# A recurrent block with experts on one core: where one quad's inverse roots are computed, the order of the first two FFN steps, and tile pairs in the output stage

## The chip, the cores and the metric

One core of one Trainium2 chip. The time is that of one launch in microseconds, the median of the runs shown. TensorE, VectorE, ScalarE and GpSimd each work through an instruction queue of their own in program order, and wait for each other by semaphores. SyncE issues loads and stores, and GpSimd the indirect ones.

## The reference, cut to what matters

x is (16, 512, 128) in float32: 16 sequences of 512 tokens.

```python
xn = layernorm(x)
u = rmsnorm(xn) * ssm_norm_w;  Bu = u @ B_w.T          # 32 states
h[t] = sigmoid(log_lambda) * h[t-1] + Bu[t]            # scan over the 512 tokens
x1 = xn + h @ C_w.T + D_skip * u
z = rmsnorm(x1) * ffn_norm_w
s = x1 + (silu(z @ w1.T) * (z @ w3.T)) @ w2.T          # FFN of width 344
probs = softmax(xn @ Wg); two of 8 experts a token, their weights normed to 1
moe = sum over the two experts e of weight * (relu(xn @ W1[e] + b1[e]) @ W2[e] + b2[e])
out = x + s * silu(moe)
```

## The kernel before, in words

Tokens lie on the 128 partitions. A sequence (group g, 0 to 15) is four tiles of 128 tokens, and four sequences are a quad (k, 0 to 3) with 16 tiles. Everything per token that is small (variances, roots, q) is one [128, 16] column block a quad.

For each quad VectorE takes statistics (`stats`, L700), then `norm_factors` (L707 to L719) makes the mean and two variances. GpSimd computes two inverse roots by `pow` with exponent -0.5: `a_pow` (L329, then the small product `shift`, L331) and `rstd_pow` (L336). `norm_scales` (L341 to L345) makes `q` and `rrms` of them. ScalarE makes the normed tiles from a_all and shift (`u_tiles`, L511; half of quad 0's on VectorE). TensorE transposes them (`u_transpose`, L1094) and multiplies by the input weights (`in_product`, L1105). ScalarE copies the result out (`in_copy`), and VectorE picks the two experts (`route`, `route_gap` L766 to L774, `route_hot` L779 to L784).

The scan is one VectorE instruction a quad (`scan`, L845). `state_output` (L1123) multiplies by C, four times a quad, and VectorE's `residual` (L853) adds each to what `v_tiles` on GpSimd (L353, L356) has put there. `v_tiles` reads the normed tiles and q. ScalarE squares the sum (`square`, L542), GpSimd scales, takes a pow, and multiplies (`z_scale_factor`, L377, L379; `z_scale`, L389): that is z, which TensorE transposes (`z_transpose`, L1142). ScalarE and VectorE split it into a high and a low part (`z_high`, `z_low`).

The main loop has 16 steps, i = 0 to 15, one FFN group each. A step has three hidden chunks (`hidden`, L1081 to L1083), each with a `silu` on ScalarE and a `gate_value` product on VectorE (L870), and the second product of the group before (`ffn_product`, L1168), which `second_residual` adds (L878). A hidden chunk waits for the gate product two chunks back. Between them stands the front work of quad 1 in steps 0 and 1, quad 2 in steps 2 and 3, quad 3 in steps 4 and 5, in an order written out by hand for each engine. It counts tokens per expert pair (`rank_products`, `rank_rows` L792 to L794, `page_counting`), gives each token a place (`places`), and carries the counts on (`next_pages`, L831 to L838). GpSimd scatters each finished row to its place in a DRAM table (`scatter`, L404).

The table has 91 slot tiles of 128 rows, each with one pair of experts. After the FFN they are read back into a ring of 16 tiles (`load_slots`, `load_sums` on SyncE, which wait until the row of the ring 16 tiles back is stored). For each tile TensorE does the two experts' products (L1263, L1275); VectorE has a weighted bias in two operations (`bias_first` L1032, `bias_second` L1037), and two weighted sums (`add_low` L1043, `add_high` L1048); ScalarE a silu for two tiles at once; GpSimd multiplies by s (`gated`, L473); VectorE adds x (`add_x`, L1053); GpSimd stores by an indirect DMA (`store`, L477). Gating runs a few tiles ahead of its store: 4 up to tile 19, then 1.

```python
for t in range(SLOT_TILES + 4):
    if t < SLOT_TILES:
        gated(t)
    for u in range(SLOT_TILES):
        if t == u + (4 if u < LONG_LAG else 1):
            store(u)
```

## Time and profile before

| | us |
|---|---|
| median of 3 runs (lowest, highest) | 409.13 (408.21, 410.67) |
| the profiled execution | 410.14 |
| its span | 408.4 |
| TensorE busy | 354.3 (87%) |
| GpSimd busy | 304.6 (75%) |
| VectorE busy | 286.2 (70%) |
| ScalarE busy | 235.1 (58%) |

The span is from the first to the last instruction of that one execution; what lies around it is in the execution's time. Busy shares are means over parts with different limits.

### The profile page before, as it was taken

What the parts mean: (1) busy time and instruction counts of PE and PEld (TensorE: products, weight loads), DVE (VectorE), ACT (ScalarE), POOL (GpSimd) and SP (SyncE); (2) the same over time, 40 slices, a digit from 0 to 9 for tenths busy, and PEclk for the clock granted to TensorE, in tenths of its full rate; (3) what the DMA queues carried; (4) which work ended last, traced back from release to release, by engine and by line L of the source; (5) the groups of instructions that cost most, each with busy time, mean ns of one, the idle gap of its engine ahead of it and who ended that gap; (6) DMA issues with size and microseconds to landing.
All of it is one profiled execution on the core that took longest, in us unless ns stands there. A gap on an engine that the chain in (4) does not pass through costs nothing.

```text
span 408.4 us, 9441 instructions
## 1 busy us (share of the span) xinstructions
PE 354.3 (87%) x2604; PEld 323.0 (79%) x2604; DVE 286.2 (70%) x1022; ACT 235.1 (58%) x679; POOL 304.6 (75%) x402
## 2 busy tenths in 40 slices
PE   0584796998998999999999999999999999999900
PEld 0571685787786878889889999999999999999900
DVE  4749579789776885864535776758888878878810
ACT  1532751863766246333337787777787787787600
POOL 3879749598889777787775577678878787787880
PEclk9999598999999999999999999999999999999965
DMA  7889999960230334453473455547645544542000
GB/s 194 219 233 327 349 350 362 356 189 22 98 121 0 113 144 159 157 191 141 152 229 115 107 133 143 141 106 191 163 133 139 160 133 122 130 115 70 3 0 0
DMA packets 59019, 63.38 MB, mean 155 GB/s; under 512 B 7698, under 2 KB 53998, under 8 KB 58967
## 3 DMA queue, kind: packets, MB, share of 16 engines
q1 hardware_dynamic: 50088, 44.76, 38.5%
q0 software_dynamic: 7392, 17.80, 12.0%
q8 instruction: 23, 0.38, 0.4%
q10 hardware_dynamic: 1488, 0.22, 0.3%
q14 instruction: 28, 0.23, 0.2%
HBM read 26.79 MB, written 37.71 MB: 158 GB/s over the span
## 4 chain that ended last, share of the span: by engine, by line
PE 53%; POOL 21%; issue 10%; DVE 7%; DMA 3%; SPq 1%; ACT 1%; POOLq 0%; DVEq 0%; ACTq 0%
PE hid L1263 17%; PE ffn L1275 9%; PE state L1275 9%; POOL slots L404 7%; PE ffn L1168 4%; POOL out_dram L477 2%; PE hid L1081 2%; POOL rows L353 2%; PE hid L1082 2%; PE hid L1083 2%; DMA gate<-in_L_attn_w_dram 1%; POOL a_all L329 1%; POOL rstd L336 1%; POOL rz L379 1%; PE inp L1253 1%
## 5 line engine op out<-in xcount | busy, mean ns | idle before, releaser
L477 POOL DMA_INDIRECT out_dram<-rows x91 | 92.5, 1016 | 32.3 <-issue 20.4
L1263 PE MATMUL hid<-x_T,W_pair 128*128 128x128 f32 x728 | 96.0, 275 | 0.0
L1263 PEld LDWEIGHTS hid<-x_T,W_pair 128*128 128x128 f32 x728 | 88.4, 192 | 0.0
L404 POOL DMA_INDIRECT slots<-rows,place_i x52 | 53.1, 1021 | 16.1 <-issue 15.3
L644 ACT ACTIVATE W_pair<-W_all 128x256 f32 x182 | 64.8, 408 | 0.0
L660 ACT ACTIVATE hid_T<-hid 128x512 f32<-128x512 f32 x91 | 54.3, 597 | 15.9 <-PE hid L1263 15.9
L556 ACT ACTIVATE gate<-hid 128x512 f32<-128x512 f32 (+1 forms) x48 | 28.1, 593 | 47.7 <-PE hid L1083 47.6
L473 POOL TENSOR_TENSOR rows<-rows 128x128 f32<-128x128 f32 x91 | 43.0, 473 | 10.2 <-ACT rows L664 4.3
L1275 PE MATMUL state<-W_all,hid_T 128*128 x368 | 48.8, 276 | 0.0
L1275 PE MATMUL ffn<-W_all,hid_T 128*128 x360 | 47.7, 275 | 0.6 <-DVE rows L1048 0.6
L1168 PE MATMUL ffn<-w2T,gate 128*128 128x128 f32 x372 | 47.7, 279 | 0.0
L1168 PEld LDWEIGHTS ffn<-w2T,gate 128*128 128x128 f32 x372 | 46.2, 196 | 1.2
L1275 PEld LDWEIGHTS state<-W_all,hid_T 128*128 128x128 f32 x368 | 44.8, 192 | 0.1
L1275 PEld LDWEIGHTS ffn<-W_all,hid_T 128*128 128x128 f32 x360 | 43.8, 192 | 0.8 <-issue 0.8
L870 DVE TENSOR_TENSOR gate<-hid,gate 128x512 f32<-128x512 f32 (+1 forms) x48 | 32.2, 684 | 15.2 <-PE hid L1083 12.3
L1032 DVE TENSOR_SCALAR rows<-W_row,rows 128x128 f32 x91 | 35.1, 386 | 4.2 <-DVE rows L1053 2.6
L1053 DVE TENSOR_TENSOR rows<-rows 128x128 f32<-128x128 f32 x91 | 29.5, 327 | 9.4 <-POOL rows L473 9.4
L1037 DVE SCALAR_TENSOR_TENSOR rows<-W_row,rows 128x128 f32<-128x128 f32 x91 | 34.7, 382 | 0.5 <-DVE rows L1032 0.2
L1043 DVE SCALAR_TENSOR_TENSOR rows<-state,rows 128x128 f32<-128x128 f32 x46 | 16.1, 349 | 23.6 <-PE state L1275 23.5
L1081 PE MATMUL hid<-z_hi,w1T_hi 128*128 128x512 f32 (+1 forms) x48 | 25.0, 520 | 3.8 <-DVE gate L870 3.5
L549 ACT ACTIVATE z_hi<-turn 128x512 fp32r<-128x512 f32 x16 | 9.5, 596 | 27.3 <-PE turn L1142 27.1
L511 ACT ACTIVATE rows<-rows,shift,a_all 128x128 f32<-128x128 f32 x56 | 22.4, 482 | 0.0
(192 smaller groups left out, 710.9 us busy)
## 6 DMA issues: line engine op xcount, KB each, us to landing
slots<-pad_row SPq DMA_DIRECT2D x7, 2535.0 KB, 24.2
rows<-slots SPq DMA_DIRECT2D x91, 130.0 KB, 2.3
rows<-slots SPq DMA_DIRECT2D x91, 65.0 KB, 2.2
rows<-in_L_attn_x_dram SPq DMA_DIRECT2D x16, 256.0 KB, 6.7
out_dram<-rows POOLq DMA_INDIRECT x91, 2.8
W_all<-in_L_ffn_W_dram SPq DMA_DIRECT2D x2, 512.0 KB, 7.8
W_row<-in_L_ffn_W_dram SPq DMA_DIRECT2D x2, 512.0 KB, 11.5
slots<-rows,place_i POOLq DMA_INDIRECT x64, 2.8
```

Of the source, the lines that this page charges most:

```text
L404: nc.gpsimd.indirect_dma_start(slots.ap(), bass.IndirectOffsetOnAxis(ap=place_i[:, t:t + 1], axis=0), rows[:, t, :], None).then_inc(scatte ...
L473: nc.gpsimd.tensor_tensor(gated_of(t), row_of(t)[:, S0:S0 + D], silu_of(t), ALU.mult).then_inc(gated_done, 1)
L477: nc.gpsimd.indirect_dma_start(out_rows, bass.IndirectOffsetOnAxis(ap=row_of(t)[:, TOKEN:TOKEN + 1].bitcast(U32), axis=0), out_of(t), None ...
L644: made = nc.scalar.activation(W1_pair[t % W1_RING][:, k], W1_all[:, bass.ds(of[k], 1), :].rearrange("p o h -> p (o h)"), ACT.Copy)
L660: nc.scalar.activation(hid_T[t % 2][:], wide[t % 4][:], ACT.Relu).then_inc(relu_done, 1)
L870: nc.vector.tensor_tensor(gate[n % GATES][0:k, :], hid[n % 2 * 2 + 1][0:k, :], gate[n % GATES][0:k, :], ALU.mult).then_inc(gv_done, 1)
L1032: nc.vector.tensor_scalar(bias_of(t), b2_all[:, bass.ds(of[0], 1), :].rearrange("p o d -> p (o d)"), row_of(t)[:, S_LO:S_LO + 1], None, AL ...
L1037: nc.vector.scalar_tensor_tensor(bias_of(t), b2_all[:, bass.ds(of[1], 1), :].rearrange("p o d -> p (o d)"), row_of(t)[:, S_HI:S_HI + 1], b ...
L1081: pe.matmul(out_ap, w_hi, v_hi, start=True, stop=False)
L1168: made = pe.matmul(bank[:, j * D:(j + 1) * D], gate[n % GATES][0:k, of], w2T[0:k, f, :], start=(f == 0), stop=(f == FC - 1))
L1263: made = pe.matmul(wide[t % 4][:, c * P:(c + 1) * P], W[:, c * P:(c + 1) * P], x_T[:, t % 4, :], start=True, stop=True)
L1275: made = pe.matmul(moe[t % 2][:, k * D:(k + 1) * D], hid_T[t % 2][:, (k * HC + c) * P:(k * HC + c + 1) * P], W, start=(c == 0), stop=(c == ...
```

## The change

1. Quad 1's two inverse roots no longer come from GpSimd's pow. The two variances and the two roots lie side by side, and `norm_roots` on VectorE computes both in one [128, 2, 16] operand: a guess from the bits, three Newton rounds of three operations, then shift. It stands with `norm_factors(1)` ahead of the first scan.
2. The order of steps 0 and 1 is changed on all four engines. Transposes and products of groups 4 and 5 go ahead of the loop; two of GpSimd's `v_tiles` go ahead of the first z; quad 0's row ends go behind the second z; quad 3's pow block moves from step 1 to step 2. On VectorE the scan of a later quad goes ahead of the step's first gate product, and quad 1's into step 0; three stats and quad 3's factors move into steps 0 to 2.
3. In the slot stage gating and adding x work on two tiles at once. The last five pairs are gated by VectorE. Adding x now waits for the store 16 tiles back, and out tiles are stored in pairs.

The core of the diff (renamed index helpers and the last small waits are left out):

```diff
@@ -40,6 +40,8 @@
+TILE_PAIRS = (SLOT_TILES + 1) // 2
+POOL_GATED = TILE_PAIRS - 5
@@ -97,9 +99,10 @@
-        minus_mean, var_eps, var_rms = sb("minus_mean", [P, TILES]), sb("var_eps", [P, TILES]), sb("var_rms", [P, TILES])
-        a_all, rstd = sb("a_all", [P, TILES]), sb("rstd", [P, TILES])
-        t1, t2, newton = sb("t1", [P, QT]), sb("t2", [P, QT]), sb("newton", [P, QT])
+        minus_mean, variances, roots = sb("minus_mean", [P, TILES]), sb("variances", [P, 2, TILES]), sb("roots", [P, 2, TILES])
+        var_rms, var_eps = variances[:, 0], variances[:, 1]
+        a_all, rstd = roots[:, 0], roots[:, 1]
+        t1, t2, newton = sb("t1", [P, QT]), sb("t2", [P, QT]), sb("newton", [P, 2 * QT])
@@ -154,16 +157,27 @@
+        def pair_rows(p, ring):
+            at = ring * RING + 2 * p % RING
+            return rows[:, at:at + len(pair_tiles(p)), :]
+        def gated_of(p):
+            return pair_rows(p, 2)[:, :, 0:D]
...
@@ -327,7 +341,7 @@
                 nc.gpsimd.tensor_tensor(a_all[:, of], var_rms[:, of], minus_half[:], ALU.pow).then_inc(a_done, 1)
-                pool.wait_ge(a_done, k + 1)
+                pool.wait_ge(a_done, max(k, 1))
                 nc.gpsimd.tensor_tensor(shift[:, of], minus_mean[:, of], a_all[:, of], ALU.mult).then_inc(shift_done, 1)
@@ -337,7 +351,10 @@
                 of = tiles_of(k)
-                pool.wait_ge(rstd_done, k + 1)
+                if k == 1:
+                    pool.wait_ge(roots_step, ROOT_STEPS)
+                else:
+                    pool.wait_ge(rstd_done, max(k, 1))
                 nc.gpsimd.tensor_tensor(t1[:], var_eps[:, of], rstd[:, of], ALU.mult)
@@ -429,20 +446,24 @@
                 v_tiles(g)
-            a_pow(1)
-            rstd_pow(1)
             norm_scales(1)
-            row_ends(0)
+            for g in range(4, 6):
+                v_tiles(g)
             for g in range(2):
...
                 z_scale(g)
+            row_ends(0)
             for i in range(B):
...
                 odd = i % 2 == 1 and quad < QUADS
-                if even:
+                if even and i:
                     for g in range(4 * quad, 4 * quad + 2):
                         v_tiles(g)
+                if i == 2:
+                    a_pow(3)
+                    rstd_pow(3)
+                    norm_scales(3)
                 if i + 2 < POOL_ZS:
@@ -453,10 +474,6 @@
                     norm_scales(2)
-                if i == 1:
-                    a_pow(3)
-                    rstd_pow(3)
-                    norm_scales(3)
                 if odd:
@@ -467,23 +484,25 @@
 
-            def gated(t):
-                pool.wait_ge(sums_loaded[t % RING], 16 * (t // RING + 2))
-                pool.wait_ge(silu_done, t // 2 + 1)
-                nc.gpsimd.tensor_tensor(gated_of(t), row_of(t)[:, S0:S0 + D], silu_of(t), ALU.mult).then_inc(gated_done, 1)
+            def gated(p):
+                for t in pair_tiles(p):
+                    pool.wait_ge(sums_loaded[t % RING], 16 * (t // RING + 2))
+                pool.wait_ge(silu_done, p + 1)
+                nc.gpsimd.tensor_tensor(gated_of(p), sums_of(p), silus_of(p), ALU.mult).then_inc(gated_done, 1)
 
             def store(t):
-                pool.wait_ge(out_done, t + 1)
+                pool.wait_ge(out_done, t // 2 + 1)
                 nc.gpsimd.indirect_dma_start(
...
 
-            for t in range(SLOT_TILES + 4):
-                if t < SLOT_TILES:
-                    gated(t)
-                for u in range(SLOT_TILES):
-                    if t == u + (4 if u < LONG_LAG else 1):
-                        store(u)
+            for p in range(TILE_PAIRS + 2):
+                if p < POOL_GATED:
+                    gated(p)
+                for of in range(TILE_PAIRS):
+                    if p == of + (2 if of < LONG_LAG // 2 else 1):
+                        for t in pair_tiles(of):
+                            store(t)
             for i in range(RING):
@@ -505,7 +524,10 @@
             def u_tiles(g):
-                act.wait_ge(shift_done, g // 4 + 1)
+                if g // 4 == 1:
+                    act.wait_ge(shift_dve, 1)
+                else:
+                    act.wait_ge(shift_done, max(g // 4, 1))
                 for j in range(TT // 2 if g < 4 else TT):
@@ -582,22 +604,26 @@
             made.then_inc(w2T_done, 1)
-            gap_to_tanh(0)
+            u_tiles(4)
+            u_tiles(5)
             square(0)
             square(1)
+            gap_to_tanh(0)
+            u_T_copy(4)
             z_high(0)
-            u_tiles(4)
-            u_tiles(5)
+            u_T_copy(5)
+            in_copy(4)
+            u_tiles(6)
             z_high(1)
-            u_tiles(6)
-            u_tiles(7)
             for i in range(B):
...
                 silu(3 * i)
+                if i == 0:
+                    u_tiles(7)
                 silu(3 * i + 1)
-                if even:
+                if even and i:
                     u_T_copy(4 * quad)
@@ -719,6 +745,15 @@
 
+            def norm_roots():
+                of = tiles_of(1)
+                dve.wait_ge(var_done, 2)
+                root_guess(roots[:, :, of], variances[:, :, of], roots_step)
+                for r in range(ROOT_ROUNDS):
+                    root_round(roots[:, :, of], variances[:, :, of], newton[:].rearrange("p (i t) -> p i t", i=2), roots_step, 1 + 3 * r)
+                dve.wait_ge(roots_step, ROOT_STEPS)
+                nc.vector.tensor_tensor(shift[:, of], minus_mean[:, of], a_all[:, of], ALU.mult).then_inc(shift_dve, 1)
+
@@ -937,39 +972,40 @@
             route(1)
+            norm_factors(1)
+            norm_roots()
             scan(0)
-            norm_factors(1)
             route(2)
             residual(0, 0)
+            residual(0, 1)
             route(3)
-            residual(0, 1)
-            route_gap(0)
             residual(0, 2)
             residual(0, 3)
+            route_gap(0)
             route_hot(0)
...
             stats(10)
+            z_low(0)
             stats(11)
             norm_factors(2)
-            z_low(0)
-            stats(12)
-            stats(13)
+            route(4)
             z_low(1)
-            stats(14)
-            stats(15)
             for i in range(B):
...
                 last = i % 2 == 0 and 2 <= i <= 2 * (QUADS - 1)
+                if odd and i > 1:
+                    scan(quad)
+                if i != 1:
+                    gate_value(3 * i)
                 if odd:
                     route_hot(quad)
-                    scan(quad)
-                gate_value(3 * i)
                 if last:
...
                 if i == 0:
+                    stats(12)
                     rank_rows(0)
@@ -977,11 +1013,14 @@
                     late_z_round(i // 9, 0)
+                if i == 2:
+                    stats(15)
+                    norm_factors(3)
                 if last:
...
                         next_pages(quad - 1)
-                if even:
+                if even and i:
                     route(4 * quad)
@@ -990,21 +1029,29 @@
                 if i == 0:
+                    gate_value(2)
                     places(0)
+                    scan(1)
                     next_pages(0)
+                    gate_value(3)
                 if even:
                     route(4 * quad + 1)
+                if i == 1:
+                    stats(13)
                 if odd:
...
                     late_z_round(i // 9, 1)
-                gate_value(3 * i + 2)
+                if i:
+                    gate_value(3 * i + 2)
                 if i == 6 or i == 9:
...
                     route(4 * quad + 2)
+                if i == 1:
+                    stats(14)
                 if odd:
@@ -1012,8 +1059,6 @@
                     route_gap(quad)
-                if i == 0:
-                    norm_factors(3)
                 if i == 6:
@@ -1048,9 +1093,19 @@
 
-            def add_x(t):
-                dve.wait_ge(gated_done, t + 1)
-                nc.vector.tensor_tensor(out_of(t), gated_of(t), row_of(t)[:, X0:X0 + D], ALU.add).then_inc(out_done, 1)
+            def add_x(p):
+                if p < POOL_GATED:
+                    dve.wait_ge(gated_done, p + 1)
+                else:
+                    for t in pair_tiles(p):
+                        dve.wait_ge(sums_loaded[t % RING], 16 * (t // RING + 2))
+                    dve.wait_ge(silu_done, p + 1)
+                    nc.vector.tensor_tensor(gated_of(p), sums_of(p), silus_of(p), ALU.mult).then_inc(last_gated, 1)
+                    dve.wait_ge(last_gated, p - POOL_GATED + 1)
+                for t in pair_tiles(p):
+                    if t >= RING:
+                        dve.wait_ge(stored[t % RING], 16 * (t // RING))
+                nc.vector.tensor_tensor(outs_of(p), gated_of(p), x_of(p), ALU.add).then_inc(out_done, 1)
 
@@ -1071,9 +1126,9 @@
                     add_high(t)
-                for u in range(SLOT_TILES):
-                    if t == u + (6 if u < LONG_LAG else 4):
-                        add_x(u)
+                for p in range(TILE_PAIRS):
+                    if t == 2 * p + (3 if p >= POOL_GATED else 4) + min(3, max(0, LONG_LAG // 2 - p)):
+                        add_x(p)
 
@@ -1201,26 +1256,30 @@
                 state_output(0, j)
+            u_transpose(4)
+            u_transpose(5)
             z_transpose(0)
-            z_transpose(1)
+            in_product(4)
             for i in range(B):
...
                 hidden(i, 0)
+                if i == 0:
+                    z_transpose(1)
                 if last:
...
                 hidden(i, 1)
-                if even:
+                if even and i:
                     u_transpose(4 * quad)
...
                     ffn_product(i - 1, range(0, TT // 2))
-                if even:
+                if even and i:
                     u_transpose(4 * quad + 1)
...
                 if i >= 1 and i + 1 < B:
```

## Rows read from the trace of the kernel before

**Rows 1.** The page: the chain that ended last, share of the span by engine.
```profile
PE 53%; POOL 21%; issue 10%; DVE 7%; DMA 3%; SPq 1%; ACT 1%; POOLq 0%; DVEq 0%; ACTq 0%
```
**Rows 2.** Waits of TensorE, 28 to 212 us: waiter, releaser, total us, times, longest.
```profile
PE turn L1142 <- POOL z L389: 6.4, 1, 6.4
PE hid L1081 <- DVE gate L870: 3.5, 1, 3.5
PE state L1123 <- DVE hs L845: 3.0, 2, 1.6
```
**Rows 3.** Waits of GpSimd, 28 to 212 us.
```profile
POOL msq L377 <- ACT squares L542: 10.5, 2, 6.0
POOL slots L404 <- DVE rows L878: 0.7, 1, 0.7
```
**Rows 4.** Timeline of GpSimd, 27 to 42: start, us, instruction, idle before and releaser.
```profile
27.16 1.28 POOL L356 TENSOR_TENSOR rows<-rows 128x512 f32<-128x512 f32 x1
30.90 2.91 POOL L329 TENSOR_TENSOR a_all<-var_rms,minus_half 128x16 f32<-128x16 f32 x1 [2.47 <-DVE var_rms L719]
40.70 1.04 POOL L389 TENSOR_TENSOR z<-rows,rz 128x512 f32<-128x512 f32 x1
```
**Rows 5.** Timeline of VectorE, 24 to 37 us.
```profile
24.12 0.16 DVE L761 FIND_INDEX8 top_i<-top,logits 128x8 uint32<-128x8 f32 x1
28.57 1.22 DVE L845 TENSOR_TENSOR_SCAN hs<-lam,state 128x512 f32<-128x512 f32 x1 [4.28 <-PE state L1112]
30.59 0.17 DVE L719 TENSOR_SCALAR var_rms<-var 128x16 f32<-128x16 f32 x1
35.56 0.68 DVE L853 TENSOR_TENSOR rows<-turn,rows 128x512 f32<-128x512 f32 x1
```
**Rows 6.** Timelines of GpSimd and of VectorE, 95 to 99 us.
```profile
95.06 1.31 POOL L356 TENSOR_TENSOR rows<-rows 128x512 f32<-128x512 f32 x1
...
95.25 1.16 DVE L771 TENSOR_TENSOR gap_q<-gap,q 128x16 f32<-128x16 f32 x1
```
**Rows 7.** Timeline of VectorE, 140 to 141 us: Newton's rounds of another root.
```profile
140.32 0.17 DVE L729 SCALAR_TENSOR_TENSOR newton<-newton,rz 128x16 f32<-128x16 f32 x1
140.53 0.17 DVE L731 SCALAR_TENSOR_TENSOR rz<-newton,rz 128x16 f32<-128x16 f32 x1
```
**Rows 8.** Timeline of TensorE, 41 to 46 us.
```profile
41.88 1.09 PE L1142 MATMUL turn<-ident,z 128*128 128x128 f32 x4 [6.38 <-POOL z L389]
...
45.15 0.78 PE L1081 MATMUL hid<-z_hi,w1T_hi 128*128 128x512 f32 x1
```
**Rows 9.** Window: length, busy us (instructions) of PE, PEld, DVE, ACT, POOL, clock.
```profile
44.00:46.00 2.00, 1.62 (x6) 1.52 (x7) 1.88 (x9) 2.00 (x6) 0.87 (x2) 0.50 1.07 362
```
**Rows 10.** Timeline of VectorE in steps 0 and 1, 53 to 76 us.
```profile
53.18 0.18 DVE L792 TENSOR_TENSOR carry<-carry,ffn 128x28 f32<-128x28 f32 x1 [1.74 <-PE ffn L1131]
...
62.97 1.22 DVE L838 SCALAR_TENSOR_TENSOR from_row<-last_end,free 128x28 f32<-128x28 f32 x1
...
68.06 0.17 DVE L771 TENSOR_TENSOR gap_q<-gap,q 128x16 f32<-128x16 f32 x1
...
73.15 0.69 DVE L853 TENSOR_TENSOR rows<-state,rows 128x512 f32<-128x512 f32 x1
```
**Rows 11.** Timeline of GpSimd, 75 to 76 us: group 3's z.
```profile
75.62 0.19 POOL L377 TENSOR_SCALAR msq<-square_of 128x4 f32<-128x4 f32 x1 [4.49 <-ACT squares L542]
```
**Rows 12.** A window of the slot phase; the page's group of the gating.
```profile
320.00:384.00 64.00, 64.00 (x576) 64.00 (x575) 51.11 (x170) 50.71 (x136) 50.23 (x69) 1.00 0.41 106
...
L473 POOL TENSOR_TENSOR rows<-rows 128x128 f32<-128x128 f32 x91 | 43.0, 473 | 10.2 <-ACT rows L664 4.3
```
**Rows 13.** Timelines of TensorE, VectorE and GpSimd at the end.
```profile
386.65 1.15 PE L1275 MATMUL state<-W_all,hid_T 128*128 x8
...
387.34 0.34 DVE L1048 SCALAR_TENSOR_TENSOR rows<-ffn,rows 128x128 f32<-128x128 f32 x1
...
396.89 0.97 POOL L477 DMA_INDIRECT out_dram<-rows  x1 [0.30 <-issue]
```

More of the change, by code:

```diff
@@ L155, in moe_of, with sums_of, x_of, outs_of @@
             return rows[:, 2 * RING + t % RING, D:2 * D]
-        def silu_of(t):
-            return rows[:, 2 * RING + t % RING, 2 * D:3 * D]
-        def gated_of(t):
-            return bias_of(t)
-        def both_of(p):
-            at = 2 * RING + 2 * p % RING
-            tiles = slice(at, at + len(pair_tiles(p)))
-            return rows[:, tiles, D:2 * D], rows[:, tiles, 2 * D:3 * D]
+        def pair_rows(p, ring):
+            at = ring * RING + 2 * p % RING
+            return rows[:, at:at + len(pair_tiles(p)), :]
+        def sums_of(p):
+            return pair_rows(p, 0)[:, :, S0:S0 + D]
+        def x_of(p):
+            return pair_rows(p, 0)[:, :, X0:X0 + D]
+        def outs_of(p):
+            return pair_rows(p, 1)[:, :, 2 * D:3 * D]
+        def gated_of(p):
+            return pair_rows(p, 2)[:, :, 0:D]
+        def moes_of(p):
+            return pair_rows(p, 2)[:, :, D:2 * D]
+        def silus_of(p):
+            return pair_rows(p, 2)[:, :, 2 * D:3 * D]
         def pair_tiles(p):
@@ L196, in build @@
         bu_t, hs_done = sem("bu_t"), sem("hs_done")
-        late_step = sem("late_step")
+        late_step, roots_step, shift_dve = sem("late_step"), sem("roots_step"), sem("shift_dve")
         rank_mm, rank_read, lean_step = sem("rank_mm"), sem("rank_read"), sem("lean_step")
@@ L663, in moe_silu @@
                 act.wait_ge(moe_done, pair_tiles(p)[-1] + 1)
-                nc.scalar.activation(both_of(p)[1], both_of(p)[0], ACT.Silu).then_inc(silu_done, 1)
+                nc.scalar.activation(silus_of(p), moes_of(p), ACT.Silu).then_inc(silu_done, 1)
             act.wait_ge(b1_loaded, 16)
@@ L741, in late_z_round @@
                 of = tiles_of(2 + k)
-                root_round(rz[:, of], msq[:, of], newton[:], late_step, (ROOT_STEPS + 1) * k + 2 + 3 * r)
+                root_round(rz[:, of], msq[:, of], newton[:, 0:QT], late_step, (ROOT_STEPS + 1) * k + 2 + 3 * r)
             def u_tiles(g):
@@ L1030, in bias_first @@
                 if t >= RING:
-                    dve.wait_ge(out_done, t - RING + 1)
+                    dve.wait_ge(out_done, (t - RING) // 2 + 1)
                 nc.vector.tensor_scalar(bias_of(t), b2_all[:, bass.ds(of[0], 1), :].rearrange("p o d -> p (o d)"),
```

2 lines of the change are left out of this document (1 added, 1 removed).

## The prediction, made before the changed kernel ran

> **What bounds the kernel now.** I read the chain of waits first, then what TensorE and GpSimd waited for between 28 and 212 us, then the timelines of single engines there, then windows of the slot phase and the timelines of its end. The chain [rows 1] gives TensorE 53% and GpSimd 21% of the span. The span has three parts.
>
> Until about 77 us nothing is steady. TensorE's largest wait after the first scan is 6.4 us for GpSimd's first z; a second of 3.5 us is for VectorE's gate product [rows 2]. GpSimd itself waited 10.5 us for ScalarE's squares, 4.49 of them ahead of the z at 75.62 [rows 3, 11]. From there to 210 us TensorE and GpSimd are both nearly full: GpSimd waits for VectorE only 0.7 us at its scatters [rows 3]. So a gain counts only if both engines get it. In the slot phase TensorE is busy 64.00 of 64.00 us, GpSimd 50.23, VectorE 51.11 [rows 12]: TensorE sets the pace, and what is done by pairs on the others isn't on the path. After TensorE's last product (386.65 + 1.15 = 387.80) the last store starts at 396.89 [rows 13]: 9.1 us in which GpSimd works off gatings and stores one by one. Those 9.1 us and the part before 77 us are where the change can act.
>
> **Step 1, the roots on VectorE.** Two pows and shift leave GpSimd, where a_all starts at 30.90 and takes 2.91 [rows 4]; the second pow is of one form with it. VectorE gets a guess, nine operations of Newton's rounds, and shift. A dependent operation of this kind starts 0.21 us after the one before (140.32, 140.53) and takes 0.17 [rows 7]. The factors of the quad take from the scan's end, about 29.7, to 30.59 + 0.17 = 30.76, 1.0 us [rows 5]. Undisturbed: 1.0 + 0.2 + 9 x 0.21 + 0.2 = 3.3 us. VectorE is free from 24.12 + 0.16 = 24.28 and the scan starts at 28.57, after 4.28 us idle [rows 5], so it would end at 27.6 and be hidden by TensorE's and ScalarE's work that the scan waits for.
>
> But the cover isn't empty. GpSimd multiplies v tiles until 27.16 + 1.28 = 28.44 [rows 4], and where VectorE's operation with two SBUF inputs meets such a product it stands still: the 16-element gap_q at 95.25 takes 1.16 us, to 96.41, next to GpSimd's product of 95.06 to 96.37 [rows 6], against 0.17 at 68.06 [rows 10]. Five operations of the factors and the nine of the rounds have two such inputs. In the four GpSimd instructions that are left at 24.28, I count the three sums through the first opening (none waits for another), then one dependent operation for each opening: gap_square, var, and the first Newton product at about 28.5. That count is mine; no row shows a chain like it. Eight operations at 0.21 and shift are left: end at 28.5 + 1.7 + 0.2 = 30.4. The scan is 1.9 us late. Bounds: 0 (no blocking at all), and 2.6 (guess and eps terms blocked too). I take 1.9, since the row at 95.25 is of the same kind of operation beside the same product.
>
> The Trainium skill (SBUF — State Buffer, Who interferes with whom) has a rule that speaks against this placement: a VectorE instruction with two SBUF inputs and a GpSimd instruction that reads SBUF exclude each other for a whole instruction. The row at 95.25 agrees, with 1.16 us; without the rule the scan would stay at 28.57.
>
> **Step 2, up to the first hidden product.** The last residual starts at 35.56 and takes 0.68 [rows 5]; it moves by 1.9, less 0.3 because a route no longer stands ahead of its neighbour: ends at 37.85. Behind it come ScalarE's square, 0.5 by its timeline, and GpSimd's scale, pow and z, which end at 40.70 + 1.04 = 41.74 now [rows 4], 2.4 us after their start. GpSimd no longer has pows there: q is done at 31.3, and the v tiles of two groups (u from ScalarE at 32.3; four products of 1.04 and 1.28, 4.7 us) by 37.1, so it waits for the square: z at 37.85 + 0.6 + 2.4 = 40.9, 0.8 us earlier. With the pows' 6 us gone, the residuals and squares are late next. TensorE now runs two transposes of u ahead, z's transpose at 41.1 instead of 41.88 [rows 8], and one input product (1.7 us at the low clock) while z_hi and z_lo are made. The first hidden product starts at 44.0 instead of 45.15 [rows 8]: 1.15 us gained. The granted clock there is 0.50, the 1.2 GHz level, after a wait of 6.4 us [rows 9, 2]; the new transposes fill only 2 to 3 us of it. I keep the low clock. If it were high, the twelve hidden products of the first two chunks, 0.43 apart now by TensorE's timeline, would take half, 2.5 us less.
>
> **Step 3, first two FFN steps.** The second z transpose moves behind the first hidden chunk (+0.9), one u transpose out of it (-0.4): rank products end at 52.5 instead of 53.18, where VectorE takes them up [rows 10]: 0.7 us gained. From there to the quad's gap_q at 68.06 VectorE works almost without a pause, 14.9 us [rows 10]. The new order takes out one route (1.0), puts in a scan (1.2) and a gate product (0.6), and next_pages falls beside GpSimd's pow instead of its tile products: its last two long operations, 0.96 and 1.22, go to 0.2 each (the 1.22 is in [rows 10]), -1.4 when something of it stays. So gap_q comes at 52.5 + 14.9 - 1.0 + 1.2 + 0.6 - 1.4 = 66.8. TensorE's wait of 3.5 us [rows 2] goes, since the third gate product no longer stands behind places and routes, but what is late next is this queue on VectorE: the wait moves behind the step's last hidden chunk, to the residual. That residual starts at 73.15 [rows 10], 5.1 us behind gap_q; factors (1.0), scan (1.1) and a gate product (0.6) are no longer between: 66.8 + 5.1 - 2.7 = 69.2, 3.9 us gained. The two stats moved into this step (0.85 each) stand where VectorE waits for TensorE (0.9 and 1.1 us), and cost nothing; without that cover 1.7.
>
> For GpSimd: tanh after gap_q at 67.0, then, by ScalarE's timeline, u tiles 1.6, silu 0.6, square 1.2: its z starts at 70.5 instead of 75.62 [rows 11], 5.1 us. Its work after that is the same, but the last pow block (quad 3) waits for factors that now stand in step 2 of the FFN, behind a residual, two gate products and a stats: about 80.7, while z, row ends and two groups' v tiles (2.4 + 1.5 + 4.7) end at 79.1. That costs 1.6 and leaves 3.5. TensorE has 3.9, but the later v tiles and scatters tie it to GpSimd. I take 3.5 at the start of the slot phase. Bounds: 1.0 (the factors in step 2 are blocked beside v tiles as in step 1, 2 us, and TensorE, idle near 67 us, falls to the low clock once more), and 7.2 (step 1 unblocked, 1.9, and 1.8 of the clock's 2.5).
>
> **Step 4, pairs.** GpSimd had two gatings at 0.47 [rows 12] and two stores a pair; now one gating of 256 elements. By 0.47 at 128 and 1.28 at 512 [rows 12, 4] that is 0.74 by interpolation, 0.2 less a pair; TensorE's pace hides it. Bounds of the gating: 0.47 and 1.28. TensorE takes 64.00 us for 576 matmuls and has 34 a pair: 3.78 us. On the path the gating is worth nothing either way as long as GpSimd's pair stays under that. The added waits (for both tiles' sums and a store 16 tiles back) stand on VectorE ahead of the pair's add; the store landed some 10 tiles before. The phase stays as it is.
>
> **Step 5, the end.** Pairs 41 to 45 are gated by VectorE. Tile 89 is summed at 387.34 + 0.34 [rows 13]; then gate and add of pair 43 with 0.1 between: 388.6. Each is taken at 0.42, between 0.17 for 16 elements and 0.69 for 512 [rows 10]. Five stores are left, at a distance of 0.97 + 0.30 = 1.27 to 1.35 when nothing stands between [rows 13]; the fifth starts at 388.7 + 4 x 1.35 = 394.1 instead of 396.89: 2.8 us gained. Pair 44 and tile 90 are ready at 390.1 and 390.7, ahead of their stores. Bounds: 1.5 (gate and add delay tile 90 and each store by 0.3) and 3.5.
>
> **The sum.** 3.5 + 2.8 = 6.3 us. The profiled execution took 410.14 us with a span of 408.4, so 403.8 and 402.1; it lay 1.0 above the median of the runs, 409.13, and from that the time is 402.8.
>
> **Rivals.** (a) Unblocked: the Newton rounds slip between GpSimd's products and the clock is granted earlier. For it: GpSimd leaves an opening between any two products. Against it: 1.16 us at 95.25 [rows 6]. Worth 2 to 4 more: 399.8. (b) VectorE binds steps 0 to 2 and gives all of the FFN part back: for it, its 14.9 us without a pause [rows 10] and stats and factors moved into the loop; then only the end is left: 406.3. (c) The slot phase becomes GpSimd's, and the kernel slower than before. A pair costs it the gating and two stores at 1.27: from a gating of 1.24 the pair reaches 3.78, and GpSimd decides. At the upper bound, 1.28, and blocked for 0.3 each time by VectorE's two-input operations, the pair is 4.12, and 41 pairs add 0.34 x 41 = 13.9: 416.7. For it: rows 6, read the other way round. Against it: 50.23 of 64.00 busy [rows 12].
>
> **How the numbers follow.** Forecast 0.50, (a) 0.22, (b) 0.20, (c) 0.06, and 0.02 for the rest. A change of 0.5%, 2.0 us, is what a measurement can tell from none, so faster means below 407.1. All of the forecast and (a) and nearly two thirds of (b) are: 0.84; same is the remainder of (b) and the rest, 0.10; slower (c), 0.06. Range: the bounds, 1.0 to 7.2 and 1.5 to 3.5, give 398.4 to 406.6, which takes in (a) and most of (b); I take 398.5 to 406.8.
>
> **What would show it.** Step 1: STT and TT operations of about 1.1 us in the factors and rounds before 28.5, scan at 30.4; wrong if the scan stays at 28.6. Step 2: z at 40.9, hidden at 44.0, granted clock 0.5 there. Step 3: no wait before the second chunk of step 1, one before its residual, z at 70.5, GpSimd waiting for factors near 80. Step 4: TensorE busy without a gap, 3.78 a pair. Step 5: last store 6.3 us after the last product. The forecast is wrong if TensorE waits for VectorE beyond 77 us more than before, or GpSimd's store timeline trails in the slot phase.

## The result, and the profile after

| | median us (runs) | ratio to before, 95% interval | profiled execution, span |
|---|---|---|---|
| before | 409.75 (16) | | 410.14, 408.4 |
| changed | 407.02 (16), 405.38 to 408.87 | 0.9942 [0.9928, 0.9956] | 406.61, 404.7 |

The change gains 2.7 us where 6.3 were forecast: 0.2 us outside the range, and next to rival (b), 406.3. The gain predicted at the end came, and 1.2 us in the stage of the slots that were not forecast. The one in the FFN part was there up to 78 us and was gone at 131 us: the first slot product starts at 214.06 us, before at 214.03.

TensorE's waits between 28 and 212 us, the answer to [rows 2]. The first z costs 1.0 in place of 6.4 us and the wait of 3.5 us for a gate product is down to 1.0; above them stand four others now, 12.7 us in all, where the scan's (L880) was 3.0 before. All waits that this view lists add up to 18.0 us before and 17.9 now: the idle time moved and did not shrink.

```profile
PE state L1178 <- DVE rows L888: 3.8, 3, 1.7
PE state L1178 <- DVE hs L880: 3.6, 1, 3.6
PE state L1149 <- issue: 3.6, 2, 2.5
PE state L1149 <- ACT u_T L541: 1.7, 1, 1.7
...
PE turn L1197 <- POOL z L406: 1.0, 1, 1.0
PE hid L1136 <- DVE gate L905: 1.0, 1, 1.0
```

VectorE's timeline at the roots (L737 to L745 are the factors, L762 to L766 the rounds, L880 the scan), against [rows 5]:

```profile
25.05 1.14 DVE L737 SCALAR_TENSOR_TENSOR gap_square<-mean_gap 128x16 f32<-128x16 f32 x1
26.11 0.16 DVE L739 TENSOR_SCALAR minus_mean<-mean_sum 128x16 f32<-128x16 f32 x1
26.22 0.98 DVE L741 SCALAR_TENSOR_TENSOR var<-square_sum,gap_square 128x16 f32<-128x16 f32 x1
...
27.32 1.26 DVE L745 TENSOR_SCALAR variances<-var 128x16 f32<-128x16 f32 x1
28.61 0.18 DVE L758 TENSOR_SCALAR roots<-variances 128x32 int32<-128x32 int32 x1
...
30.96 1.21 DVE L880 TENSOR_TENSOR_SCAN hs<-lam,state 128x512 f32<-128x512 f32 x1
```

The scan starts 2.4 us later than before, and the first group gains in spite of it: z and the first hidden product on GpSimd's and TensorE's timelines, against [rows 4, 8].

```profile
40.51 1.04 POOL L406 TENSOR_TENSOR z<-rows,rz 128x512 f32<-128x512 f32 x1
...
41.70 0.73 PE L1197 MATMUL turn<-ident,z 128*128 128x128 f32 x4
...
43.84 0.80 PE L1136 MATMUL hid<-z_hi,w1T_hi 128*128 128x512 f32 x1
```

In steps 0 and 1 the gain grows: the residual of 73.15 [rows 10] starts at 70.00, and GpSimd's scale for the z of 75.62 [rows 11] at 71.28 after a wait of 4.73 for ScalarE's squares. TensorE ends the hidden chunk ahead of group 8's first u transpose at 78.8 (78.41 + 0.40) where before it was 82.2 (81.84 + 0.40): 3.4 us ahead. Then, on VectorE, on TensorE (this kernel, and the kernel before), and on GpSimd:

```profile
76.21 1.17 DVE L837 TENSOR_SCALAR count_i<-total_i 128x28 int32<-128x28 int32 x1
77.41 0.96 DVE L839 CAST pages_now<-count_i 128x28 f32<-128x28 int32 x1
...
78.63 1.17 DVE L844 TENSOR_TENSOR_SCAN page_ends<-ones,page_counts 128x29 f32<-128x29 f32 x1
...
80.55 0.68 DVE L888 TENSOR_TENSOR rows<-state,rows 128x512 f32<-128x512 f32 x1
...
83.56 0.17 DVE L745 TENSOR_SCALAR variances<-var 128x16 f32<-128x16 f32 x1
```
```profile
81.33 0.63 PE L1149 MATMUL state<-ident,rows 128*128 128x128 f32 x4 [2.52 <-issue]
```
```profile
82.08 0.61 PE L1094 MATMUL state<-ident,rows 128*128 128x128 f32 x4
```
```profile
74.94 1.04 POOL L370 TENSOR_TENSOR rows<-Dw_row,q 128x512 f32<-128x512 f32 x1
...
78.42 1.31 POOL L373 TENSOR_TENSOR rows<-rows 128x512 f32<-128x512 f32 x1
83.87 3.15 POOL L343 TENSOR_TENSOR roots<-variances,minus_half 128x16 f32<-128x16 f32 x1 [4.13 <-DVE variances L745]
```

Quad 1's page counting runs beside GpSimd's v products of 74.94 to 79.73, and three operations that take 0.2 elsewhere take 1.17, 0.96 and 1.17. The residual behind them comes late, and TensorE waits 2.52 us ahead of its transpose. The profile names no releaser for that wait. I take it for the residual, which ends at 80.55 + 0.68 = 81.23 and reads the buffer that the transpose overwrites. Of 3.4 us 0.75 are left (81.33; before, 82.08). GpSimd waits 4.13 us for the factors. Its last v products then end at 98.43, before at 98.74, and the rank products of quad 3 start at 131.90 (131.91).

The stage of the slots is shorter for two reasons, TensorE's windows first, of before and of after (length, busy us and instructions, clock, DMA share, GB/s):

```profile
274.00:304.00 30.00, 29.26 (x260) 1.00 0.61 164
```
```profile
274.00:304.00 30.00, 30.00 (x272) 1.00 0.59 158
```

And before, on VectorE and TensorE:

```profile
273.75 0.29 DVE L1053 TENSOR_TENSOR rows<-rows 128x128 f32<-128x128 f32 x1 [1.70 <-POOL rows L473]
```
```profile
275.38 1.15 PE L1275 MATMUL ffn<-W_all,hid_T 128*128 x8 [0.59 <-DVE rows L1048]
```

Before, TensorE lost 12 matmuls once: at 275.38 it waited 0.59 for a weighted sum, behind an add for which VectorE had waited 1.70 for a gating that stood behind two stores. Twelve matmuls are 1.3 us at 64.00 / 576 each [rows 12]. With pairs it doesn't stop there, and its last product ends at 385.44 + 1.15 = 386.59, 1.2 us earlier. After that, on GpSimd:

```profile
385.44 1.15 PE L1334 MATMUL state<-W_all,hid_T 128*128 x8
```
```profile
393.22 0.97 POOL L495 DMA_INDIRECT out_dram<-rows  x1 [0.31 <-issue]
```

The last store starts 6.63 us after the last product; before it was 9.09 [rows 13].

### The profile page after: what moved, and what is told of

Same layout as the page of the kernel before. It is cut to its first block, busy times and chain, and to the rows that moved or that the text cites. A ratio compares the mean times of both kernels' runs of the same rounds, so it can differ in the third digit from the quotient of the medians.

```text
span 404.7 us, 9351 instructions
## 1 busy us (share of the span) xinstructions
PE 354.5 (88%) x2604; PEld 323.0 (80%) x2604; DVE 297.1 (73%) x993; ACT 235.7 (58%) x679; POOL 290.8 (72%) x349
## 4 chain that ended last, share of the span: by engine, by line
PE 68%; DVE 9%; POOL 7%; issue 6%; DMA 3%; ACT 2%; SPq 2%; DVEq 0%; POOLq 0%; ACTq 0%
PE hid L1322 20%; PE state L1334 10%; PE ffn L1334 10%; PE ffn L1223 5%; POOL slots L421 4%; PE hid L1136 3%; PE hid L1137 3%; PE hid L1138 3%; PE inp L1160 3%; PE state L1178 3%; PE ffn L1186 2%; DMA gate<-in_L_attn_w_dram 2%; PE state L1149 1%; PE inp L1312 1%; PE turn L1312 1%
## 5 line engine op out<-in xcount | busy, mean ns | idle before, releaser
L495 POOL DMA_INDIRECT out_dram<-rows x91 | 91.0, 1000 | 32.3 <-issue 19.9
L491 POOL TENSOR_TENSOR rows<-rows 128x256 f32<-128x256 f32 x41 | 36.8, 898 | 14.3 <-ACT rows L690 10.3
L1077 DVE TENSOR_SCALAR rows<-W_row,rows 128x128 f32 x91 | 43.0, 472 | 5.7 <-issue 2.8
L1223 PE MATMUL ffn<-w2T,gate 128*128 128x128 f32 x372 | 46.4, 274 | 0.0
L1223 PEld LDWEIGHTS ffn<-w2T,gate 128*128 128x128 f32 x372 | 44.9, 191 | 1.2
L1082 DVE SCALAR_TENSOR_TENSOR rows<-W_row,rows 128x128 f32<-128x128 f32 x91 | 33.7, 371 | 0.3 <-DVE rows L1077 0.2
L533 ACT ACTIVATE rows<-rows,shift,roots 128x128 f32<-128x128 f32 x56 | 22.6, 485 | 3.1 <-DVE shift L755 3.1
L1108 DVE TENSOR_TENSOR rows<-rows 128x256 f32<-128x256 f32 (+1 forms) x46 | 22.4, 486 | 0.9 <-POOL rows L491 0.7
```

What stands on the lines that cost most here:

```text
L491: nc.gpsimd.tensor_tensor(gated_of(p), sums_of(p), silus_of(p), ALU.mult).then_inc(gated_done, 1)
L495: nc.gpsimd.indirect_dma_start(out_rows, bass.IndirectOffsetOnAxis(ap=row_of(t)[:, TOKEN:TOKEN + 1].bitcast(U32), axis=0), out_of(t), None ...
L1077: nc.vector.tensor_scalar(bias_of(t), b2_all[:, bass.ds(of[0], 1), :].rearrange("p o d -> p (o d)"), row_of(t)[:, S_LO:S_LO + 1], None, AL ...
L1082: nc.vector.scalar_tensor_tensor(bias_of(t), b2_all[:, bass.ds(of[1], 1), :].rearrange("p o d -> p (o d)"), row_of(t)[:, S_HI:S_HI + 1], b ...
L1223: made = pe.matmul(bank[:, j * D:(j + 1) * D], gate[n % GATES][0:k, of], w2T[0:k, f, :], start=(f == 0), stop=(f == FC - 1))
```

## The experiments

The kernels of one group ran on one chip with runs of the kernel before, and kernels of different groups are compared by their ratios. Every execution also has a mean granted clock: the changed kernel's six executions of clock 0.968 or more took 405.38 to 406.95, the ten of 0.959 to 0.964 took 406.70 to 408.87. So a kernel's median goes with how long TensorE was at its lower level, and one trace shows one case of it.

**slots_only and order_only: the change in two halves.** Each is the kernel before with one half of the diff.

> The kernel before with only the slot stage of the change (pairs, the last five gated by VectorE); roots and orders as before. Theory A (the FFN part of the change brings nothing, since the slot phase starts at 214.06 us after and 214.03 before): the whole gain is here, 2.5 to 3.7 us below the kernel before, 406.0 to 407.2; last store about 6.6 us after TensorE's last product instead of 9.1. Theory B (the FFN part brings 1 us or more in most executions, which one profile doesn't show): 1 to 1.7 us gained, 408.0 to 408.8.

> The kernel before with only the roots on VectorE and the new orders; slot stage as before. Theory A: same as before, 409.2 to 410.0, with TensorE about 3.4 us ahead at the last hidden chunk before 78.7 us, then a wait of about 2.5 us for the transpose of u, and the slot phase starting at 214.0. Theory B: 1 us or more below before.

Measured: slots_only 405.29 us, 0.9907 [0.9887, 0.9928]. order_only 410.58 us, 1.0034 [1.0016, 1.0053]. Their product, 0.9941, is the changed kernel's ratio. The stage of the slots is the whole gain, 3.9 us, a little more than the 2.5 to 3.7 of its expectation. The roots and the new orders cost 1.4 us in the median, which neither of order_only's theories had. In slots_only the stage takes 172.53 us and the last store starts 6.63 after the last product; in order_only 173.72 and 9.09, with the same 0.59 stop at 275.52.

The trace of order_only also loses what it had gained, but not as the changed kernel's does. On TensorE and GpSimd:

```profile
71.08 2.08 PE L1153 MATMUL state<-C_blocks,hs 128*128 128x512 f32 x2 [4.37 <-DVE rows L873]
```
```profile
84.58 3.15 POOL L330 TENSOR_TENSOR roots<-variances,minus_half 128x16 f32<-128x16 f32 x1 [4.58 <-DVE variances L730]
```

Of the three operations of page counting only the cast is long (1.14 us; the other two take 0.18 and 0.22). But TensorE's granted clock is 0.61 and 0.54 from 68 to 76 us, around its wait of 4.37, and the products that page counting waits for end 2.4 us later than in the changed kernel (73.35 + 3.30, for 71.91 + 2.30). The wait for the factors is the same in both, 4.58 and 4.13, and the first slot product starts at 214.17. So the stretched counting is not the only way to lose the gain: in this trace a low clock in step 1 stands in its place. That is one trace, and no run isolates the clock there.

**factors_early and pow_back: which wait gives the gain back.**

```diff
 factors_early (VectorE's order, on top of the change)
+            stats(13)                # behind the last route, ahead of z_low(1)
@@ step 0 @@
+                    stats(14)
@@ step 1 @@
-                    stats(13)
+                    stats(15)
-                    stats(14)
+                    norm_factors(3)
@@ step 2 @@
-                    stats(15)
-                    norm_factors(3)
 pow_back: the same, and GpSimd's a_pow(3), rstd_pow(3), norm_scales(3)
 in step 1, ahead of the v tiles, instead of in step 2
```

> The changed kernel, with quad 3's statistics and factors moved earlier on VectorE (stats 13 ahead of the second z_low, stats 14 beside stats 12, stats 15 and the factors into step 1); GpSimd's order unchanged, so page_counting of quad 1 still lies beside v tiles 8 and 9. Theory A (two causes: page_counting is stopped by the shared read port, and GpSimd waits 4.1 us for the factors): GpSimd's wait goes and its a_pow starts near 79.8 instead of 83.87, TensorE's wait of 2.5 us near 79 to 81 stays; 0.5 to 2.5 us below the changed kernel. Rival R (the FFN part is pinned later, between 84 and 134 us, by GpSimd's or TensorE's own work there): within 0.5 us of the changed kernel.

> The same as factors_early, and GpSimd's pow block of quad 3 back in step 1, behind group 3's z, as in the kernel before. Theory A: the pow (no product that holds the port) lies beside page_counting, which then takes 1.3 us instead of 4.0; TensorE's wait of 2.5 us near 79 us goes, GpSimd has no wait for factors, the slot phase starts 3 to 3.5 us earlier, near 210.8; 403.2 to 404.5 us. Rival R: the slot phase still starts at 213.5 to 214.1, 406.5 to 407.5 us.

Measured: factors_early 404.87, 0.9888 [0.9867, 0.9908]; pow_back 405.06, 0.9904 [0.9886, 0.9921]. Both are below the changed kernel, by 2.2 and 1.6 us, and not told apart from each other or from slots_only. The first is as expected; pow_back's median is above the 403.2 to 404.5 of its expectation. With GpSimd in its pow instead of its products, page counting isn't stretched (pow_back, VectorE and GpSimd):

```profile
76.96 0.18 DVE L837 TENSOR_SCALAR count_i<-total_i 128x28 int32<-128x28 int32 x1
77.18 0.18 DVE L839 CAST pages_now<-count_i 128x28 f32<-128x28 int32 x1
...
77.62 0.22 DVE L844 TENSOR_TENSOR_SCAN page_ends<-ones,page_counts 128x29 f32<-128x29 f32 x1
```
```profile
73.99 2.90 POOL L343 TENSOR_TENSOR roots<-variances,minus_half 128x16 f32<-128x16 f32 x1 [1.09 <-DVE variances L745]
```

In factors_early three operations of page counting still took about 1 us (1.15, 0.96 and 1.14, with the v products beside them; which ones are hit hangs on where they start), and the wait for the factors was gone: GpSimd's pow started at 80.35 in place of 83.87. But its trace shows no gain from that. TensorE waited 2.7 us ahead of its transposes, and its granted clock fell behind that wait, as it didn't in pow_back. Windows of factors_early and of pow_back:

```profile
84.00:88.00 4.00, 4.00 (x27) 0.68 0.95 318
```
```profile
84.00:88.00 4.00, 4.00 (x33) 1.00 0.93 293
```

The first slot product starts at 214.27 in factors_early, no earlier than the changed kernel's 214.06, and at 210.83 in pow_back. So with both causes undone the traces show the gain, and with the factors' wait alone undone they don't. In the medians it is the other way: the first edit gains 2.2 us and the second adds nothing to it. The profiled executions, 406.89 for factors_early (its highest) and 403.37 for pow_back (its lowest), show more difference than there is.

**roots_free: are the roots stretched by GpSimd's products?** v_tiles(2) and v_tiles(3) go behind norm_scales(1), that is, quad 1's.

```diff
-            for g in range(4):
+            for g in range(2):
@@ behind norm_scales(1) @@
-            for g in range(4, 6):
+            for g in range(2, 6):
```

> The changed kernel with GpSimd's v tiles of groups 2 and 3 moved behind norm_scales of quad 1, so that no product of GpSimd lies beside VectorE's factors and roots. Theory P (the shared read port is what stretched them): the factors' five two-input operations take 0.17 to 0.19 us each instead of up to 1.14, the shift ends near 27.8 instead of 31.03, and the scan starts at 28.7 instead of 30.96. The first residual then waits for v tiles at about 33.5 (34.47 before), so the end moves by less than 1 us. Rival Q (the operations are slow where they stand because 32-element operands or late statistics make them so): the scan still starts near 31.

Measured: 405.53, 0.9902 [0.9876, 0.9927]. VectorE's factors and scan:

```profile
24.39 0.17 DVE L737 SCALAR_TENSOR_TENSOR gap_square<-mean_gap 128x16 f32<-128x16 f32 x1
...
24.89 0.17 DVE L745 TENSOR_SCALAR variances<-var 128x16 f32<-128x16 f32 x1
...
28.36 1.22 DVE L880 TENSOR_TENSOR_SCAN hs<-lam,state 128x512 f32<-128x512 f32 x1 [0.85 <-PE state L1167]
...
32.99 0.69 DVE L888 TENSOR_TENSOR rows<-state,rows 128x512 f32<-128x512 f32 x1 [2.47 <-POOL rows L373]
```

With no product beside them the operations take 0.17, the roots are hidden, and the scan waits for TensorE as it did before the change. The first residual now waits 2.47 us for the v tiles that were moved, and of the 2.6 us gained at the scan 1.5 are left there (32.99, in the changed kernel 34.47), 1.4 at z (39.13, 40.51) and none at quad 1's rank products (71.51, 71.42). The median gains 1.6 us on the changed kernel, where less than 1 was expected. The trace doesn't show where: its span, 405.1, is no shorter than the changed kernel's 404.7.

**pool_gates_all: what gating the last pairs on VectorE is worth.** `POOL_GATED = TILE_PAIRS`.

> The changed kernel with all 46 pairs gated by GpSimd, none by VectorE. Theory A (2.5 of the slot stage's 3.9 us come from gating the last pairs on VectorE, the rest from gating and adding by pairs): the last store starts about 8.3 us after TensorE's last product instead of 6.6, and the kernel is 1.2 to 2.0 us slower than the changed one. Rival B (the end is bound by the stores' own distance, whoever gates): within 0.5 us of the changed kernel, last store about 6.9 us after the last product.

Measured: 409.86, 1.0021 [1.0005, 1.0038], 3.2 us above the changed kernel, more than expected. In its trace the last store is 8.65 us after the last product (6.63) and the stage takes 0.4 longer; that is 2.4, and 0.8 us of the median is not located. Its gating of a pair, GpSimd near the end, with nothing beside it:

```profile
389.13 0.74 POOL L491 TENSOR_TENSOR rows<-rows 128x256 f32<-128x256 f32 x1
```

**pow_back_again and pow_back_busy: what the clock is worth.** The first is pow_back for a second trace. The second also has four 128x512 products whose result nobody reads, so that TensorE doesn't stop while it waits for the first group; it computes more than the reference asks, and otherwise the same.

```diff
+            def keep_busy(n):
+                for i in range(n):
+                    pe.matmul(hid[3][:], ident[:], C_blocks..., start=True, stop=True)
+            keep_busy(2)
             for j in range(TT):
                 state_output(0, j)
+            keep_busy(1)
             u_transpose(4)
+            keep_busy(1)
             u_transpose(5)
```

> pow_back unchanged, for a second trace of it: its first trace was of its fastest execution (403.4 us, median 405.1). If executions differ by when TensorE's clock falls and rises between 36 and 75 us, this trace has a slot phase that starts later than 208.15 us and more time at the granted clock 0.5 before 80 us; if they differ in the slot phase or at the end, the slot phase starts near 208 again.

> pow_back with four added 128x512 matmuls on TensorE whose result nobody reads: two ahead of the first state output, one ahead of each of the transposes of u of groups 4 and 5. Theory K (the low clock between 40 and 48 us comes from TensorE's idle stretches, and costs up to 2.5 us there): the granted clock stays 1.0 from 36 to 50 us, the rank products of quad 0 start near 46.5 instead of 48.8, and 1 to 2 us of it reach the end: ratio to pow_back 0.995 to 0.998. Rival: the time there is VectorE's and ScalarE's, and what TensorE gains is waited away again: same time as pow_back.

Measured: pow_back_again 403.83 us, in a single execution (pow_back's profiled one: 403.37). Its first slot product starts at 211.29, pow_back's at 210.83, so two traces have it some 3 us ahead of the changed kernel. The 0.46 between them is the whole difference of the two times, but the second trace doesn't have the longer time at the low clock that its expectation named as the reason. pow_back_busy 400.84 (400.02 to 401.87), 0.9801 [0.978, 0.9822]: 4.2 us below pow_back, twice the 1 to 2 us expected, and the fastest of all. TensorE's windows of pow_back_again and of pow_back_busy:

```profile
41.00:45.00 4.00, 3.66 (x18) 0.66 1.06 358
45.00:49.00 4.00, 4.00 (x12) 0.50 1.07 356
```
```profile
41.00:45.00 4.00, 3.41 (x18) 1.00 1.06 361
45.00:49.00 4.00, 4.00 (x32) 1.00 1.06 357
```

The counts of matmuls don't compare, since the first kernel's window holds mostly hidden products and the second's many shorter ones. Hidden products of one form do: they start 0.43 us apart at clock 0.50 (45.21, 45.64, 46.07) and 0.23 apart at 1.00 (42.00, 42.23, 42.47). And the first z already starts 2.4 us sooner, at 38.43 for 40.80.

**slots_busy, after_busy, free_busy: does a held clock need the new orders?** slots_busy is slots_only with keep_busy(2) ahead of the first state output, keep_busy(5) ahead of the first and keep_busy(1) ahead of the second z transpose: eight products, not the nine of its expectation. after_busy is the changed kernel with pow_back_busy's four. free_busy is pow_back_busy with roots_free's edit.

> The kernel before with the slot stage of the changed kernel (405.3 us, ratio 0.991), and nine 128x512 products that nobody reads: two ahead of the first state output, five while TensorE waits for z(0), one ahead of the second z transpose. No order is laid anew. Theory C (the clock): TensorE's granted clock between 33 and 50 us rises from 0.5 to 1.00, the state outputs take 1.0 us each in place of 1.7, z(0) comes about 1.5 us sooner and the first hidden products cost 2 us less: some 3.5 us less, 401.8, ratio 0.982 to 0.984, so the held clock pays without the new orders. Theory O (the orders): what is gained ahead of 50 us is waited for again at 60 to 75 us, where this order has its residual and its two late z tiles, and the time stays above 404, ratio 0.988 to 0.992.

> The changed kernel with four such products at the same places as in pow_back_busy, the factors of the last quad left where the change puts them. If the clock's gain (4.2 us in pow_back_busy over pow_back) goes through whatever VectorE's order, the time is 402.8, ratio 0.984. If page counting beside the v tiles and the late factors give it back, as they gave back the 3.4 us of the changed kernel, it is 405.5 to 407, ratio 0.991 to 0.994. I expect the first, since the whole chain of the first group moves ahead.

> pow_back_busy with GpSimd's products v(2) and v(3) behind the first quad's scales, as in roots_free, so that VectorE's roots meet no product beside them. By the theory that each of the two causes costs by itself, the scan starts at 28.4 in place of 30.2 us, z(0) comes 1 to 1.5 us sooner, and the time is 399.4 (399.0 to 400.2), ratio 0.976 to 0.978. If GpSimd's v tiles bind behind it (they start 1.5 us later), there is no gain: 400.8, ratio 0.980.

Measured: slots_busy 402.98 (402.55 to 403.53), 0.9849 [0.9833, 0.9864]; after_busy 403.26, 0.9855 [0.9834, 0.9877]; free_busy 402.43, 0.9846 [0.9821, 0.9872]. TensorE's windows of slots_only and of slots_busy:

```profile
37.00:41.00 4.00, 0.00 (x0) 0.59 1.06 362
41.00:45.00 4.00, 2.03 (x9) 0.50 1.07 362
45.00:49.00 4.00, 4.00 (x13) 0.63 1.08 342
```
```profile
37.00:41.00 4.00, 3.60 (x9) 1.00 1.06 362
41.00:45.00 4.00, 2.16 (x11) 1.00 1.06 360
45.00:49.00 4.00, 4.00 (x22) 1.00 1.06 362
```

slots_busy gains 2.4 us on slots_only, less than the 3.5 that I expected, with no order laid anew. Its z came no sooner (40.63, in slots_only 40.37), since GpSimd was behind it; only the products got shorter. after_busy gains 3.6 us on the changed kernel, as expected, and the two meet: with such products in both, this change's orders are worth nothing measurable (0.9849 and 0.9855). With pow_back's places for quad 3 they are worth about 2 us (0.9801).

The clock is held only around the added products. TensorE's window of after_busy:

```profile
41.00:45.00 4.00, 3.41 (x11) 0.57 1.06 361
```

It has 0.55 and 0.60 from 65 to 73 us too, slots_busy 0.74 and 0.83 from 61 to 69, and pow_back_busy 0.62 from 53 to 57. What these runs compare is kernels with the added products, and not kernels at one clock.

free_busy's first expectation, 399.4, failed. It comes nearer to the second, no gain, and is by the ratios even 1.8 us slower than pow_back_busy, at the edge of what the intervals tell apart: the scan starts at 28.38, and GpSimd's v tiles, moved back, bind behind it. z on the timelines of free_busy and of pow_back_busy:

```profile
36.40 1.29 POOL L373 TENSOR_TENSOR rows<-rows 128x512 f32<-128x512 f32 x1
...
39.15 1.04 POOL L406 TENSOR_TENSOR z<-rows,rz 128x512 f32<-128x512 f32 x1
```
```profile
38.43 1.04 POOL L406 TENSOR_TENSOR z<-rows,rz 128x512 f32<-128x512 f32 x1
```

The 0.72 us lost here is still there at the rank products of quad 3 (126.59, 125.87). At the first slot rows TensorE then waits 0.81 for their load, and the last product ends at 381.07, 1.06 later than pow_back_busy's 380.01.

## Why the prediction was wrong, step by step

**Step 1, nearly the right size, one reason short.** Forecast: scan at 30.4, 1.9 us late; it came at 30.96, 2.4 late. My count of one operation for each opening of GpSimd held for gap_square and var. What I left out is the term that I had only in the bound, the eps operation L745: 1.26 us. roots_free shows that the products beside them are the cause: without them each takes 0.17. Its median is 1.6 us lower, where I had 1.9, but its trace doesn't carry that to the end. The Trainium skill (SBUF — State Buffer, Who interferes with whom) names VectorE instructions with two SBUF inputs. The 1.14 and 0.98 us agree. The same section of the Trainium skill says that `tensor_scalar` and casts can run in a mode that takes both ports, and contend then too; I had left that out. L745 and L837 are `tensor_scalar` and L839 is a cast, and they were held up in the same way (1.26, 1.17 and 0.96 us), which agrees, though no trace shows their mode.

**Step 2 held at its end, in part by luck.** z at 40.51 + 1.04 = 41.55 (forecast 40.9), transpose 41.70 (41.1), hidden product 43.84 (44.0). z came only 0.2 us earlier than before, not 0.8, and from its transpose to the hidden product it took 2.1 us, not 2.9: the two errors cancel. The low clock held: 0.50 from 44 to 48 us.

**Step 3 is the step that failed, in its second half.** Up to 78 us it was right: residual 70.00 (69.2), z's scale 71.28 (70.5), 3.4 us gained on TensorE (3.9). Then one term was wrong: page counting of quad 1, which the new order puts beside v tiles, stood in the sum at its undisturbed time. I checked it for quad 0 and not for quad 1. It cost 0.99 + 0.78 + 0.95 us, by the rows at 0.18, 0.18 and 0.22 in pow_back, 2.7 together. It stands ahead of the residual, which comes late for TensorE, and ahead of the factors of quad 3. These came at 83.73 (83.56 + 0.17) instead of 80.7, so GpSimd waited 4.13 and not 1.6. The factors themselves weren't blocked (0.17 to 0.18 us each), which is what my lower bound feared. "Cost nothing" held for the two stats: behind them VectorE still waits 0.22 us for the rank products.

The outcome is rival (b), and my lower bound for this part, 1.0, should have been 0, or less: order_only is slower than before, by 1.4 us. I had put the same contention into step 1 and didn't ask for it at each later place that the order moved. How far this step explains the medians is not settled. Undoing the factors' wait, or both, gives back 2.2 or 1.6 us and no more, so that the kernel is level with slots_only; the 3.5 us forecast don't come even then. Beside the added products the same edit is worth 2.2 us (0.9801 for 0.9855).

**Step 4 was wrong in the other direction.** "The phase stays as it is": it took 1.2 us less, because the one stop at 275 us went. slots_only and order_only bear this out: the stop is gone with the pairs and stays without them. It stood in the trace before; I had read only the window from 320 to 384. The estimate of 0.74 us for a gating of 256 elements is what it takes undisturbed; with VectorE beside it the mean was 0.90, and rival (c) wasn't near.

**Step 5 was right.** 6.63 us from the last product to the last store, forecast 6.3: 2.46 us gained where I had 2.8.

**The sum.** In the traces 0 + 1.2 + 2.5 = 3.7 (span 408.4 to 404.7), for 6.3. In the medians it is 2.7: the profiled execution of before lies 0.4 above its median, that of the changed kernel 0.4 below. As a gain, 2.7 is even above the sum of my lower bounds, 1.0 + 1.5 = 2.5, but by luck: the FFN part was below its bound and the stage of the slots, 1.2 + 2.5, above its own of 3.5. And the range hung on 409.13, the median of three runs; that of sixteen is 409.75.

**What stays open.** Why factors_early and pow_back, which differ by 3.4 us in their traces, don't differ in their medians. The fall of the clock behind the 2.7 us wait is in factors_early's trace and not in pow_back's; I take it that most executions of factors_early don't have it, which no run shows. Why the orders bring no gain in the medians even with both causes undone. Where the 1.6 us of roots_free and the 0.8 us of pool_gates_all come from.

## What to carry to other kernels

When an order is laid anew, go through every small VectorE operation that moves and ask what GpSimd does beside it then; do it for the last place of the pattern as for the first. A gain that one engine makes in a stretch counts only where the next shared wait ends earlier. And where TensorE waits several microseconds ahead of dense work, try first to keep it busy: eight products that nobody reads gave more (2.4 us) than all the reordering.

## What the runs showed of the hardware that I had not expected

- Beside GpSimd's 128x512 products of 1.04 to 1.31 us, VectorE's operations with a single tensor input are held up too: 1.26 us for a 16-element multiply-add of constants, 1.17 for a shift of 28 integers, 0.96 for a cast. A scan of 29 elements, with two inputs, took 1.17. Beside GpSimd's pow they aren't: 0.18 for the cast and 0.22 for the scan, in pow_back.
- GpSimd's pow takes 3.15 us at 83.87, and 3.37 at 83.93 in factors_early, both beside VectorE's 448-element operations; in pow_back, beside small ones, 2.90 and 2.93.
- TensorE's hidden products start 0.23 us apart at granted clock 1.00 and 0.43 at 0.50. Eight added products that nobody reads kept the clock at 1.00 from 37 to 49 us in slots_busy. Its executions spread over 1.0 us, those of slots_only over 2.3 (404.04 to 406.34); but free_busy's spread over 3.6, so added products don't always make the runs alike.
